# Local-attention tower: the feed-forward weights of a layer loaded in two groups instead of one

**Trace summary.** How to read it: one execution, slowest core, us unless ns; L and a number is a source line. 1 busy time by engine, 2 the same in 40 slices (tenths; PEclk the granted TensorE clock), 3 DMA queues, 4 the chain that set the end, 5 groups by cost and what they waited for, 6 DMA issues and landing times. The chain is left out here.

```text
span 4883.1 us, 95063 instructions
## 1 busy us (share of the span) xinstructions
PE 4472.3 (92%) x29952; PEld 2937.4 (60%) x29952; DVE 3163.2 (65%) x5591; ACT 2649.5 (54%) x7286; POOL 1906.8 (39%) x1604
## 2 busy tenths in 40 slices
PE   4689995999999999999999999999999688885999
PEld 2444442666666666666666666666666466663666
DVE  4455553777777777777777777777777466664222
ACT  1224342677767776777677767776777333332222
POOL 1001112555555554555555545555555133331000
PEclk9789997999999999999999999999999889896999
DMA  0000003111121112111211121112111200000000
GB/s 18 0 2 1 1 1 133 30 33 33 33 91 31 32 32 87 33 33 33 92 33 33 33 87 32 31 33 66 33 33 31 93 25 13 13 9 21 5 6 6
DMA packets 142250, 169.92 MB, mean 35 GB/s; under 512 B 34215, under 2 KB 123930, under 8 KB 140252
## 3 DMA queue, kind: packets, MB, share of 16 engines
q1 hardware_dynamic: 141404, 168.44, 12.1%
q0 software_dynamic: 768, 0.53, 0.0%
HBM read 99.01 MB, written 20.99 MB: 25 GB/s over the span
## 5 line engine op out<-in xcount | busy, mean ns | idle before, releaser
L1130 PE MATMUL lt_a<-lt_wqkv,lt_xsT 128*128 (+1 forms) x2304 | 1109.0, 605 | 2.6 <-ACT lt_xsT L1343 2.6
L1633 POOL TENSOR_TENSOR lt_turn_s<-lt_raw,lt_rot_s 128x512 f32<-128x512 f32 x384 | 661.5, 1743 | 1051.4 <-DVE lt_ss L1473 1051.4
L1381 ACT ACTIVATE lt_sm<-lt_sm,lt_minus_max 128x128 f32<-128x128 f32 x1536 | 594.3, 396 | 1.1
L1130 PEld LDWEIGHTS lt_a<-lt_wqkv,lt_xsT 128*128 128x128 f32 x2304 | 403.0, 191 | 313.6 <-issue 298.3
L1638 POOL TENSOR_TENSOR lt_rn<-lt_ss,lt_minus_half 128x16 f32<-128x16 f32 x192 | 560.1, 2917 | 0.0
L1130 PE MATMUL lt_o<-lt_w,lt_yT 128*128 128x341 f32 x1536 | 480.2, 456 | 15.3 <-ACT lt_yT L1402 15.3
L1351 ACT ACTIVATE lt_raw<-lt_a 128x512 f32<-128x512 f32 x384 | 228.2, 594 | 449.3 <-PE lt_a L1130 446.5
L1471 DVE TENSOR_REDUCE lt_ss<-lt_turn_s 128x16 f32<-128x1024 f32 x192 | 233.5, 1216 | 309.3 <-issue 167.5
L1130 PEld LDWEIGHTS lt_o<-lt_w,lt_yT 128*128 128x128 f32 x1536 | 287.5, 193 | 177.1 <-issue 47.7
L1130 PE MATMUL lt_o<-lt_wo,lt_oT 128*128 128x256 f32 x1536 | 347.2, 379 | 0.0
L1481 DVE TENSOR_TENSOR lt_turn_c<-lt_raw,lt_rot_c 128x1024 f32<-128x1024 f32 x192 | 335.4, 1747 | 0.0
(11 more groups left out here) (265 smaller groups left out, 8939.7 us busy)
## 6 DMA issues: line engine op xcount, KB each, us to landing
lt_v_back<-lt_v SPq DMA_DIRECT2D x192, 256.0 KB, 2.9
lt_wqkv<-in_ffn_wqkv SPq DMA_DIRECT2D x6, 3072.0 KB, 14.5
lt_xs<-tower_rows SPq DMA_DIRECT2D x192, 64.0 KB, 1.8
lt_x<-tower_rows SPq DMA_DIRECT2D x96, 128.0 KB, 2.0
tower_rows<-lt_out_tile SPq DMA_DIRECT2D x96, 128.0 KB, 1.7
lt_w<-in_ffn_w SPq DMA_DIRECT2D x6, 1364.0 KB
lt_trig<-in_trig SPq DMA_DIRECT2D x48, 128.0 KB, 2.1
lt_wo<-in_ffn_wo SPq DMA_DIRECT2D x6, 1024.0 KB, 5.5
```

The costliest lines, as they stand in the source:

```text
L1130: return nc.tensor.matmul(out, lhsT, rhs, start=start, stop=stop)
L1381: last = nc.scalar.activation(tile, tile, ACT.Exp, bias=minus_max[b][:, r, e, i:i + 1], accum_out=total[:, r, e, i:i + 1])
L1633: last = nc.gpsimd.tensor_tensor(turn_s[:, half, :, first:first + H2], raw[b][:, half, :, other:other + H2], rot_s[:, half, first:first + ...
```

**Timings so far.**

| | before |
|---|---|
| median of 3 runs | 4884.73 us (4882.49 to 4889.33) |
| profiled execution, its time | 4884.8 us |
| its span, with the mean granted clock | 4883.1 us, 0.956 |
| PE busy over the span | 4472.3 us (92%) |
| DVE busy | 3163.2 us (65%) |
| ACT busy | 2649.5 us (54%) |
| POOL busy | 1906.8 us (39%) |
| DMA moved, mean | 169.92 MB, 35 GB/s |

**Task.**

```python
for i in range(DEPTH):                               # DEPTH = 6
    x = attn_layer(shift_tokens(x), Wqkv[i], q_scale[i], k_scale[i], Wo[i]) + x
    x = ffn_layer(shift_tokens(x), ln_g[i], ln_b[i], W1[i], b1[i], W2[i], b2[i]) + x

def ffn_layer(x, g, bln, W1, b1, W2, b2):
    mu = x.mean(-1, keepdims=True)
    var = ((x - mu) ** 2).mean(-1, keepdims=True)
    xn = (x - mu) / jnp.sqrt(var + 1e-05) * g + bln
    hg = xn @ W1 + b1                                # W1: 256 x 1364
    a, gate = jnp.split(hg, 2, -1)
    return a * jax.nn.gelu(gate, approximate=False) @ W2 + b2    # W2: 682 x 256
```

**Modification.** The group is split. W1, b1, b2 and the norm's gains and biases (five transfers, counted on `wff_in`) are issued as soon as their own last readers in the old layer are done: `x1_kept` for b2 and the fourth `hidden_kept` for the rest. That point lies ahead of the two copies of values in SyncE's slot. W2 (two transfers, on a semaphore of its own, `w2_in`) stays behind `contracted`, and only `contract` waits for it. At the start of the tower the five are issued ahead of the wait for `consts_set`, and W2 behind it.

```diff
-        wqkv_in, wo_in, wff_in = sem("wqkv_in"), sem("wo_in"), sem("wff_in")
+        wqkv_in, wo_in, wff_in, w2_in = sem("wqkv_in"), sem("wo_in"), sem("wff_in"), sem("w2_in")
...
             def load_wff(l):
-                w2_l = w2_dram[bass.ds(l, 1), :, :]
                 sp.dma_start(w1[:, :, :], w1_dram[bass.ds(l, 1), :, :].rearrange("l (c p) n -> p (l c) n", p=P))\
                     .then_inc(wff_in, 16)
...
+
+            def load_w2(l):
+                w2_l = w2_dram[bass.ds(l, 1), :, :]
                 sp.dma_start(w2[:, 0:FC - 1, :], w2_l[:, 0:(FC - 1) * P, :].rearrange("l (c p) n -> p (l c) n", p=P))\
-                    .then_inc(wff_in, 16)
+                    .then_inc(w2_in, 16)
                 sp.dma_start(w2[0:FTAIL, FC - 1, :], w2_l[:, (FC - 1) * P:F, :].rearrange("l p n -> p (l n)"))\
-                    .then_inc(wff_in, 16)
+                    .then_inc(w2_in, 16)
...
                 if b == 1 and real((u + 1, 0)):
                     load_keep(u + 1)
+                if new_layer is not None:
+                    sp.wait_ge(s["x1_kept"], nth("x1_kept", 2 * u + b))
+                    sp.wait_ge(s["hidden_kept"], nth("hidden_kept", 2 * u + b, 3))
+                    load_wff(new_layer)
                 M(move_values)
                 V(keep_values)
                 if new_layer is not None:
                     sp.wait_ge(s["contracted"], nth("contracted", 2 * u + b))
-                    sp.wait_ge(s["x1_kept"], nth("x1_kept", 2 * u + b))
-                    load_wff(new_layer)
+                    load_w2(new_layer)
                 C(store)
...
+            load_wff(0)
             sp.wait_ge(consts_set, 1)
-            load_wff(0)
+            load_w2(0)
             load_xs(1, 0)
...
 # expand (TensorE), keep_yT (ScalarE), keep_gate (VectorE), keep_x1 (GpSimd):
-                    pe.wait_ge(wff_in, 16 * 7 * ((u >> TILE_BITS) + 1))
+                    pe.wait_ge(wff_in, 16 * 5 * ((u >> TILE_BITS) + 1))
...
             def contract(u, b, scores_ahead):
                 k = 2 * u + b
+                pe.wait_ge(w2_in, 16 * 2 * ((u >> TILE_BITS) + 1))
                 pe.wait_ge(s["out_added"], nth("out_added", k - 1))
```

More of the change, by code:

```diff
@@ L1398, in keep_yT @@
             def keep_yT(u, b):
-                act.wait_ge(wff_in, 16 * 7 * ((u >> TILE_BITS) + 1))
+                act.wait_ge(wff_in, 16 * 5 * ((u >> TILE_BITS) + 1))
                 act.wait_ge(s["yT_full"], nth("yT_full", 2 * u + b))
@@ L1541, in keep_gate @@
                 if j == 0:
-                    dve.wait_ge(wff_in, 16 * 7 * ((u >> TILE_BITS) + 1))
+                    dve.wait_ge(wff_in, 16 * 5 * ((u >> TILE_BITS) + 1))
                 dve.wait_ge(s["expanded"], nth("expanded", k, j))
@@ L1646, in keep_x1 @@
                 nc.gpsimd.tensor_scalar(x1_prev[b][:, :], x1[b][:, P:D], keep[:, :], None, ALU.mult)
-                pool.wait_ge(wff_in, 16 * 7 * ((u >> TILE_BITS) + 1))
+                pool.wait_ge(wff_in, 16 * 5 * ((u >> TILE_BITS) + 1))
                 pool.wait_ge(h_stored[b], 16 * (u + 1))
```

**Outcome.** Change in run time: -0.53%.

| | before | after |
|---|---|---|
| median of 5 runs | 4884.46 us | 4857.03 us (4854.53 to 4861.95) |
| ratio | | 0.9947, 95% interval 0.9936 to 0.9958 |
| profiled execution, its time | 4884.8 us | 4856.55 us |
| its span, mean granted clock | 4883.1 us, 0.956 | 4854.8 us, 0.958 |
| PE busy | 4472.3 us | 4464.8 us |

What follows compares the result with a forecast made beforehand. The prediction took the tower to be bound by TensorE between layer boundaries, with standstill at them: 4884.7 - 20.6 (standstill) - 2.5 (slow clock) + 1.5 (remaining waits) = 4863 us, between 4856 and 4873.

Steps and rivals of the forecast that it cites:

- Bound by TensorE between the boundaries: Inside a layer of the tower, TensorE's matmuls are busy for all 32.00 us of a 32 us window, at clock 1.00.
- The first five transfers of the feed-forward group, issued early, landed by about 1391 us: At the first boundary, W1, b1, b2 and norm values, issued some 13 us earlier, land before ScalarE's wait at 1399.3.
- The whole 20.6 us of standstill put on the wait for the feed-forward group: At the five layer boundaries, TensorE's 20.6 us standstill comes from this load and is won back nearly whole.
- 2.5 us for the slow clock behind the stalls: At the five boundaries, matmuls slowed after the gap give back 0.5 us each, 2.5 us in all.
- 1.5 us left for waits on smaller transfers behind Wqkv: Allowance of 1.5 us against the gain, for remaining waits behind Wqkv, now issued closer to W2.
- The way to a time that is not faster: Next slot's mask and input rows queue behind W2 and Wqkv: 5 us per boundary, some 4887 us; within 0.2% 0.07, slower 0.02.

**Why the prediction was right, and what it mis-sized.**

The prediction was 4863 us, between 4856 and 4873; the median measured is 4857.03 us (ratio 0.9947, 0.9936 to 0.9958), near the lower end of the range.

**The main cause.** At each of the five layer boundaries TensorE stood still behind transfers that were issued in one burst when the old layer's last unit was done. Issuing W1, b1, b2 and the norm's values some 12 us earlier, while the DMA engines had little to do, takes 2.2 MB out of that burst; the DMA engines' share of busy time was 0.06 in the 20 us before it. TensorE's standstill at the boundaries, 20.6 us over five, goes to none, and so do 8.1 us by which matmuls behind the stalls were slowed by the clock; the spans of the two profiled executions differ by 28.3 us. With the early issue kept but all seven transfers counted together again the kernel took 4856.7 us, the whole gain; with the two groups counted apart but issued at the old place 4886.3 us, none of it (the kernel before took 4882.0 us beside both). With the start of the tower as before and only the boundaries changed it took 4856.6 us, so the gain lies at the boundaries.

**Bound by TensorE between the boundaries: right.** Its matmuls are busy for 32.00 of 32 us in windows inside a layer, and 20.6 us of standstill and 8.1 us of slowed matmuls, 28.7 us, went at the boundaries, and the span is 28.3 us shorter.

**The first five transfers of the feed-forward group, issued early, landed by about 1391 us: right, with room to spare.** At the first boundary W1 went out at 1379.8 and landed in 6.3 us, the last of the five by 1388.5; ScalarE first asks for it at about 1400.6.

**The whole 20.6 us of standstill put on the wait for the feed-forward group: wrong in its reading, right in its sum, and the sum by luck.** Only 13.5 us of it stood ahead of the first expansion. The other 7.1 us stood some 10 us later, at the second round of scores, where VectorE waited for the mask row (`band`, 64 KB), issued behind the group and the 3 MB of Wqkv. The prediction named that row only as a risk, and the rows to see it were there (a wait of the scores on the mask, 0.86 us at the first boundary and 2.55 and 2.58 at the next two). It went with the same change for two reasons that no run takes apart: with 2.2 MB out of the burst the row landed 8.2 us after its issue at the first boundary instead of 11.1, and with five issues fewer ahead of it SyncE issued it 3.4 us sooner. It lands at 1406.5, and VectorE starts on it at 1406.8; at the third boundary VectorE still waits 1.4 us for it. The runs show that the two stalls are tied. With the group merely split at the old place the first fell from 13.5 us to 1.4 and the second rose from 7.1 to 19.0. With Wqkv alone moved one tile later the second fell to nothing, the first stayed at 12.9, and the kernel took 4877.99 us, 0.1% less, with no change still inside the interval. With both edits it took 4862.4 us beside 4884.5 before, though nothing was issued early.

**2.5 us for the slow clock behind the stalls: the term that was mis-sized.** It was 8.1 us: 1.5 to 1.8 us of extra matmul time at each boundary, not 0.5. The row for it was in hand: eight matmuls took 4.22 us where their like take 2.46, 1.76 us more at one boundary. Five times that is 8.8 us.

**1.5 us left for waits on smaller transfers behind Wqkv: not needed.** One wait for the mask row was left, 1.4 us of VectorE's, and it did not reach TensorE. This term and the one for the clock both lean to a longer time and do not make up for each other. With 20.6 + 8.1 = 28.7 us and no such allowance the sum would have been 4884.7 - 28.7 = 4856.0 us, beside 4857.0 measured.

**The way to a time that is not faster,** a new stall of 5 us on the mask or input rows, did not come in the changed kernel. It is what happened with the split alone, at the old place: 4.7 to 4.8 us at each of the first four boundaries, and 4886.3 us. The early issue is what keeps the changed kernel from it.

**What to carry to other kernels.**

Where a stage starts with a burst of transfers, list everyone who waits for a part of it, in the order in which they come to their waits, and when each part lands. Serving the first alone hands its stall to the next; what helps is to take bytes out of the burst (issue them as soon as their buffer is free), or to serve the first apart and put the bytes that nobody wants soon behind the burst. Price a stall of TensorE by its length and by the slowed matmuls behind it, read from the rows of the same stall against the same matmuls elsewhere.

**What the runs showed of the hardware.**

**The burst keeps the DMA engines busy throughout, and a small transfer behind it waits.** Around the stalls of the kernel before, at the first boundary and then at the second, and last behind the first stall of the second boundary in the kernel with Wqkv moved, the window's columns being length, busy time of PE, PEld, DVE, ACT and POOL, PEclk, DMA share and GB/s:

```profile
1402.10:1405.00 2.90, 0.00 (x1) 0.03 (x1) 0.00 (x0) 0.70 (x2) 0.65 (x1) 1.00 1.09 449
1405.00:1409.20 4.20, 4.20 (x12) 2.33 (x12) 1.91 (x3) 4.20 (x20) 1.59 (x3) 0.59 1.02 433
...
1902.26:1904.78 2.52, 0.00 (x1) 0.04 (x1) 0.00 (x0) 0.70 (x3) 0.65 (x1) 1.00 1.14 447
1904.78:1911.67 6.89, 6.88 (x56) 4.53 (x56) 2.33 (x4) 6.86 (x24) 4.28 (x4) 1.00 0.99 401
1911.67:1914.22 2.55, 0.00 (x1) 0.03 (x1) 1.39 (x3) 1.35 (x4) 1.19 (x1) 0.91 0.20 55
1914.22:1918.55 4.33, 4.33 (x36) 2.49 (x36) 4.29 (x9) 0.00 (x0) 0.00 (x0) 0.66 0.00 0
...
1904.27:1909.10 4.83, 4.83 (x11) 2.50 (x11) 1.91 (x3) 4.83 (x21) 2.21 (x3) 0.50 0.01 2
```

While the burst runs, the busy share of the 16 engines is about 1 and they move 401 to 449 GB/s. The 64 KB mask row issued behind the weights takes 11.1 us to land, where the median of its 48 transfers is 1.9 us; with W1 and the biases out of the burst it takes 8.2 us, with Wqkv out of it 4.6 (all at the first boundary). The Trainium skill, DMA: Bandwidth & Descriptors, "Where 436 GB/s comes from", derives a ceiling of 435 GB/s from the 16 ports into SBUF; the trace is near it, with 449, 3% above, in its fullest window of 2.9 us. The same section of the Trainium skill has the HBM side bind loads from HBM at about 358 GB/s; these are loads from HBM on one core, and the measured 401 to 449 GB/s decide against that figure here. The Trainium skill, DMA: Bandwidth & Descriptors, "Issuing engines are not separate DMA queues", says that transfers end up on the same 16 DMA engines whoever issues them; no run here issued the mask row from another engine.

**What the slow clock costs does not follow from the length of the stall.** The granted clock is 0.59 over the 4.2 us behind a stall of 2.90 us, and 0.50, TensorE's lower level of 1.2 GHz, over 4.8 us behind the stall of 2.91 us in the kernel with Wqkv moved. Stalls of 2.3 to 2.9 us in that kernel cost 1.7 to 3.1 us of slowed matmuls, stalls of 4.7 to 4.8 us in the kernel with the split alone 1.7 to 2.5 us. At the second and third boundary of the kernel before, stalls of 2.52 and 2.00 us were followed by matmuls of nearly the usual length (2.53 us for 2.46), and only the second stall by slow ones; stalls of up to 0.8 us cost 0.07 us. The Trainium skill, TensorE: Matmul & The Clock Gate, "Part 1: The HAM clock gate (the "warmup" mystery)", has the clock at one of two levels, 1.2 and 2.4 GHz, by how busy TensorE was shortly before; the two levels are what these rows show, a mean between them being a window that holds both.
